# A graph network kernel: gathered rows as TensorE's weights in the third pass, and VectorE in place of GpSimd for splitting x

## The edit

In the third pass each float32 product takes the 128 gathered rows as weights and the one-hot as moving data, so the sums come out as channel by window in PSUM, and VectorE adds them from there. `turn_sums`, ScalarE's copy of the sums and their buffers and semaphores go. VectorE's loop is rotated: the first step stands ahead of it, and a turn holds steps 1 to 4, so that the last add of a group follows the first weights of the next. In the prologue the subtractions stand in VectorE's program, three blocks ahead of the index work, four in the midst and the rest behind it; GpSimd only loads.

```diff
@@ TensorE, third pass
-                pe.wait_ge(s_copied, c * SLOTS + (s + 3))
+                pe.wait_ge(p2.added, c * SLOTS + (s + 3))
                 for u in range(UNITS):
-                    o = u % TILES * TILE
-                    last = nc.tensor.matmul(psum[o:o + WIN, s % 2, 0:C], onehot[:, s, u, :], rows2[:, s, u, :],
-                                            start=(u < TILES), stop=(u >= UNITS - TILES), tile_position=(0, o))
+                    last = nc.tensor.matmul(psum[:, 6 + s % 2, 0:WIN], rows2[:, s, u, :], onehot[:, s, u, :],
+                                            start=(u == 0), stop=(u == UNITS - 1))
                 last.then_inc(p2.used, 1)
-            def turn_sums(c, s):
-                pe.wait_ge(s_copied, c * SLOTS + (s + 1 + SLOTS))
-                pe.wait_ge(p2.added, c * SLOTS + (s + 3))
-                pe.sem_inc(s_gate)
-                nc.tensor.matmul(psum[:, 6 + s % 2, 0:WIN], sums_sb[:, s % 2, :], stacked[0:TALL, :],
-                                 start=True, stop=True).then_inc(s_turned, 1)
...
                     weighted_sums(c, s)
                     look_up(c, s)
-                    turn_sums(c, s)
@@ ScalarE, third pass
                     copy_meta(b * (SLOTS * UNITS) + (s + AHEAD) * UNITS, s + AHEAD)
-                    act.wait_ge(p2.used, c * SLOTS + (s + 1 + SLOTS))
-                    act.wait_ge(s_turned, c * SLOTS + (s + 1))
-                    nc.scalar.activation(sums_sb[:, s % 2, :], psum[0:TALL, s % 2, 0:C], ACT.Copy).then_inc(s_copied, 1)
                     scale(c * SLOTS + (s + 2), (s + 1) % SLOTS)
@@ VectorE, third pass
             def add_sums(c, w, s):
-                dve.wait_ge(s_turned, c * SLOTS + (s + 3))
+                dve.wait_ge(p2.used, c * SLOTS + (s + 1 + SLOTS))
...
+            def step(c, b, s):
+                low_one_hot(c, s)
+                w = weigh(c, b, s + 1)
+                if s:
+                    add_sums(c, w, s - 1)
...
-                with dve.Fori(0, NB) as b:
-                    c = c0 + b
-                    for s in range(SLOTS):
-                        low_one_hot(c, s)
-                        w = weigh(c, b, s + 1)
-                        if s:
-                            add_sums(c, w, s - 1)
-                    add_sums(c, load_offset(b, SLOTS - 1), SLOTS - 1)
+                step(c0, 0, 0)
+                with dve.Fori(0, NB - 1) as b:
+                    for s in range(1, SLOTS + 1):
+                        step(c0 + b, b, s)
+                for s in range(1, SLOTS):
+                    step(c0 + (NB - 1), NB - 1, s)
+                add_sums(c0 + (NB - 1), load_offset(NB - 1, SLOTS - 1), SLOTS - 1)
@@ GpSimd, prologue
-            for b in range(NBLK + 1):
-                if b < NBLK:
-                    pool.wait_ge(s_xhi, b + 1)
-                    nc.gpsimd.tensor_tensor(x_in[b % XBUF], x_in[b % XBUF], part(0, b), ALU.subtract).then_inc(s_xr, 1)
-                if b:
-                    pool.wait_ge(s_xmid, b)
-                    nc.gpsimd.tensor_tensor(part(2, b - 1), x_in[(b - 1) % XBUF], part(1, b - 1), ALU.subtract)\
-                        .then_inc(s_split, 1)
-                    if b - 1 + XBUF < NBLK:
-                        pool.wait_ge(s_split, b)
-                        load_block(b - 1 + XBUF)
+            for b in range(XBUF, NBLK):
+                pool.wait_ge(s_split, b - XBUF + 1)
+                load_block(b)
@@ VectorE, prologue
+            def split_x(b):
+                if b < NBLK:
+                    dve.wait_ge(s_xhi, b + 1)
+                    nc.vector.tensor_tensor(x_in[b % XBUF], x_in[b % XBUF], part(0, b), ALU.subtract).then_inc(s_xr, 1)
+                if b:
+                    dve.wait_ge(s_xmid, b)
+                    nc.vector.tensor_tensor(part(2, b - 1), x_in[(b - 1) % XBUF], part(1, b - 1), ALU.subtract)\
+                        .then_inc(s_split, 1)
+            SPLIT_FIRST = 3
+            for b in range(SPLIT_FIRST):
+                split_x(b)
...
                     chain(nc.vector.tensor_scalar(capped, dst_rel, float(N - 1), None, ALU.min))
+                    for b in range(SPLIT_FIRST, NBLK // 2):
+                        split_x(b)
...
+            for b in range(NBLK // 2, NBLK + 1):
+                split_x(b)
             dve.wait_ge(s_pp, 1)
```

More of the change, by code:

```diff
@@ L230, in graph_kernel @@
         picked = scratch[:, o3:o3 + KEPT * NT].rearrange("p (u t) -> p u t", u=KEPT)
[L231 to L236, removed]
+        assert o3 + KEPT * NT <= 5 * BLK
         taken0 = [0]
@@ L403, in graph_kernel @@
         s_meta = sem("p2_kept_meta_ready")
-        s_copied = sem("p2_sums_copied")
         s_wt = sem("p2_weights_ready")
-        s_stack = sem("p2_stacked_identity")
-        s_turned = sem("p2_sums_turned")
         s_gathered = sems("p2_rows_gathered", SLOTS)
@@ L595, in load_block @@
                     pool.dma_start(x_in[b % XBUF][0:left, full, :], x[lo + full * P:N, :]).then_inc(s_xin[b % XBUF], 16)
-            def part(k, b):
-                return blk(x_parts[k][:, b * BLK:(b + 1) * BLK])
             for b in range(XBUF):
                 load_block(b)
-            for b in range(NBLK + 1):
-                if b < NBLK:
-                    pool.wait_ge(s_xhi, b + 1)
-                    nc.gpsimd.tensor_tensor(x_in[b % XBUF], x_in[b % XBUF], part(0, b), ALU.subtract).then_inc(s_xr, 1)
-                if b:
-                    pool.wait_ge(s_xmid, b)
-                    nc.gpsimd.tensor_tensor(part(2, b - 1), x_in[(b - 1) % XBUF], part(1, b - 1), ALU.subtract)\
-                        .then_inc(s_split, 1)
-                    if b - 1 + XBUF < NBLK:
-                        pool.wait_ge(s_split, b)
-                        load_block(b - 1 + XBUF)
+            for b in range(XBUF, NBLK):
+                pool.wait_ge(s_split, b - XBUF + 1)
+                load_block(b)
             pool.wait_ge(s_win, 1)
@@ L1096, in _ @@
             act.wait_ge(s_parts, 1)
-            act.sem_inc(s_copied, SLOTS)
             def copy_meta(at, m):
@@ L1147, in _, with part @@
             nc.vector.tensor_copy(counter, counter_i)
+            def part(k, b):
+                return blk(x_parts[k][:, b * BLK:(b + 1) * BLK])
+            def split_x(b):
[9 more added lines that the diff above has]
+                split_x(b)
             loads = sum(1 for c in range(CH) if min(FULL, (c + 1) * P) > c * P) + (REST > 0)
@@ L1570, in _ @@
             dve.wait_ge(s_s2c, NBLK)
-            nc.vector.tensor_tensor(stacked, ident[:, 0:WIN], ident[:, TILE:TILE + WIN], ALU.add).then_inc(s_stack, 1)
             dve.sem_inc(p2.added, SLOTS)
```

## The program it belongs to

```python
x = _layernorm(x + _L0_gnn_ref(x, W1, b1, W2, src, dst))   # (x1 - x2) * deg + segment_sum(x2[src], dst)
x = _layernorm(x + _L1_gnn_ref(x, (src, dst), ...))
# _L1_gnn_ref, cut:
ew   = sigmoid(gelu(concat(x[row], x[col]) @ mlp_w1 + mlp_b1) @ mlp_w2 + mlp_b2)[:, 0]
dinv = rsqrt(segment_sum(ew_with_loops, col))
norm = dinv[row] * ew * dinv[col]
out  = segment_sum((x @ conv_w)[row] * norm[:, None], col) + conv_b
```

## Where the time went without the edit

| | |
|---|---|
| time, median of two runs | 8437.46 us |
| profiled execution: its own time, its span | 8417.6 us, 8415.8 us |
| busy share of the span | PE 72%, PEld 62%, DVE 54%, ACT 39%, POOL 70% |
| granted clock, mean | 0.723 |
| granted clock by fortieths: slices 2 to 13, 16 to 32, 34 to 40 | 0.9 or more, 0.5, 0.7 to 0.9 |
| third pass, 7200 to 8000 us | 216 steps, so 3.70 us a step |
| in it, waits in total: ACT L1119 on PE L935, PE L935 on ACT L1107 | 274.0 us, 250.0 us |
| third pass, 7400 to 7600 us: busy of PE, DVE, ACT, POOL; clock | 137.28, 140.59, 121.11, 104.36 us; 0.89 |
| prologue, 40 to 75 us: busy of DVE, ACT, POOL | 34.92, 15.30, 31.45 us of 35 |

### One profiled run, no edit

The page is one execution under the profiler, slowest core; times in us unless marked ns, Lnnn a source line. Parts: engine busy times, 40 slices in busy tenths (PEclk is TensorE's granted clock), DMA queues, the critical chain, the costliest instruction groups (busy, mean ns, idle before and its releaser), DMA issues.

```text
span 8415.8 us, 220341 instructions
## 1 busy us (share of the span) xinstructions
PE 6049.0 (72%) x66486; PEld 5226.7 (62%) x66486; DVE 4514.3 (54%) x20344; ACT 3255.6 (39%) x9247; POOL 5895.8 (70%) x6108
## 2 busy tenths in 40 slices
PE   4999998888997666666666666666666656666665
PEld 4888887777886555555555555555555545556655
DVE  7777777777777333333333333333333357776677
ACT  3444444444445222222222222222222236665565
POOL 6777777777775777777777777777777755555554
PEclk7999999999998555555555555555555579898898
DMA  3222222222225444444444444444444466666665
GB/s 115 60 61 60 60 61 60 60 60 60 60 60 141 117 120 119 119 119 120 119 119 119 119 119 119 119 120 120 120 120 120 120 162 197 195 198 191 190 199 151
DMA packets 942732, 982.31 MB, mean 117 GB/s; under 512 B 295532, under 2 KB 789478, under 8 KB 942442
## 3 DMA queue, kind: packets, MB, share of 16 engines
q0 software_dynamic: 248592, 517.70, 23.6%
q1 hardware_dynamic: 353577, 294.08, 12.2%
q10 hardware_dynamic: 340530, 170.14, 7.4%
HBM read 782.42 MB, written 202.27 MB: 117 GB/s over the span
## 4 chain that ended last, share of the span: by engine, by line
POOL 48%; issue 25%; PE 11%; DVE 7%; ACT 6%; DMA 1%; DVEq 1%; POOLq 0%; ACTq 0%; SPq 0%
POOL arena L627 35%; POOL arena L639 12%; ACT arena L1107 5%; PE psum L935 4%; DVE arena L1592 2%; PE psum L805 2%; PE psum L755 2%; PE psum L923 1%; DMA arena<-in_x_dram,idx 1%; PE psum L741 1%; DVE arena L1249 1%; DVE arena L1323 1%; DVEq L1335 0%; ACT y_all L1040 0%; DVE acc L1155 0%
## 5 line engine op out<-in xcount | busy, mean ns | idle before, releaser
L627 POOL DMA_INDIRECT arena<-table,idx x4040 | 3849.1, 953 | 1717.4 <-issue 1127.9
L639 POOL DMA_INDIRECT arena<-in_x_dram,idx x1944 | 1888.3, 971 | 625.9 <-issue 604.4
L1005 ACT ACTIVATE arena<-psum 128x294 bf16<-128x294 f32 x2608 | 1086.9, 417 | 1323.4 <-PE psum L741 1190.5
L869 PE MATMUL psum<-ident,arena 128*40 128x128 f32 x3248 | 760.4, 415 | 1081.4 <-DVE arena L1249 1081.4
L1514 DVE TENSOR_TENSOR arena<-psum,arena 128x512 f32<-128x512 f32 x404 | 279.5, 692 | 2163.8 <-DMA arena<-table,idx 2151.8
L877 PE MATMUL psum<-arena 40*128 40x64 f32 x6464 | 1402.9, 408 | 0.2
L805 PE MATMUL psum<-arena,y_all 128*128 128x96 bf16 x15876 | 1390.8, 210 | 0.0
L877 PEld LDWEIGHTS psum<-arena 40*128 40x128 f32 x6464 | 1347.8, 317 | 43.9 <-ACT arena L1073 11.7
L805 PE MATMUL psum<-arena 128*128 128x96 bf16 x7938 | 1266.4, 211 | 0.0
L869 PEld LDWEIGHTS psum<-ident,arena 128*40 128x40 f32 x3248 | 437.5, 145 | 1281.5 <-issue 1129.7
L805 PEld LDWEIGHTS psum<-arena,y_all 128*128 128x128 bf16 x15876 | 1161.1, 101 | 38.0
(11 more groups left out here) (226 smaller groups left out, 8051.1 us busy)
## 6 DMA issues: line engine op xcount, KB each, us to landing
edge_rows<-arena ACTq DMA_DIRECT2D x404, 384.0 KB, 3.3
arena<-edge_rows SPq DMA_DIRECT2D x404, 384.0 KB
arena<-src_lo SPq DMA_DIRECT2D x406, 192.0 KB
arena<-table,idx POOLq DMA_INDIRECT x4040
arena<-in_x_dram,idx POOLq DMA_INDIRECT x1944
arena<-x_pad SPq DMA_DIRECT2D x162, 64.0 KB
x_part<-arena ACTq DMA_DIRECT2D x162, 64.0 KB
table<-arena SPq DMA_DIRECT2D x14, 672.0 KB, 4.9
```

What stands on the lines that cost most here:

```text
L627: pool.indirect_dma_start(out=place[:, s, u, :], out_offset=None, in_=table, in_offset=bass.IndirectOffsetOnAxis(idx[:, s, u:u + 1], 0)).t ...
L639: pool.indirect_dma_start(out=rows0[:, k % SLOTS0, u, :], out_offset=None, in_=x, in_offset=bass.IndirectOffsetOnAxis(idx0[:, q:q + 1], 0) ...
L869: last = nc.tensor.transpose(oh_psum(at % 2)[:, u * P:(u + 1) * P], onehot[:, at, u, :], ident[:, :])
L1005: nc.scalar.activation(cnt[:, half * HALF:(half + 1) * HALF, j * SPAN:(j + 1) * SPAN], psum[:, j % RING, 0:HALF * SPAN].rearrange("p (h d) ...
```

## Forecast, written ahead of the run

The third pass was taken to be bound by a ring over two steps, 6.7 us or 3.35 a step; at 3.40 with loop ends, 404 x 0.30 = 121 us saved, plus some 10 in the prologue: 8306 us, range 8225 to 8400.

## Timing with the edit

Change in run time: +5.4%.

The kernel became slower: 8891.4 us, the median of two runs (8886.81 and 8895.99), against 8437.46 us; ratio 1.0538, 95% interval 1.0493 to 1.0583. The profiled execution took 8886.81 us, its span is 8885.0 us, its mean granted clock 0.640 where it was 0.723.

What follows compares the result with a forecast made beforehand.

Steps and rivals of the forecast that it cites:

- the sixteen instructions of the sums: Third pass: 128 rows as weights make sixteen TensorE instructions take about 1.78 us, where they took 0.85.
- The half clock as the way in which it ends slower: Third pass: longer weight loads at half clock, TensorE 5.5 us a step, kernel about 9170 us; slower by over 2%: 0.07.
- The 0.98: Third pass: time in us that TensorE's look-up takes in each step, a term of the two-step sum.
- a step of 3.40: Third pass: predicted step in us with loop ends, 3.35 without; TensorE's own work in it is 2.8 us.
- a ring over two steps: Third pass: picking 1.77, scaling 1.84, sums 1.78, look-up 0.98, handovers 0.3; 6.7 us, or 3.35 a step.
- The ring in which ScalarE scales, TensorE sums and ScalarE copies: Third pass: scaling 1.84 us, sums 1.07, then the copy; sums start 3.38 us apart; the change removes it.
- Once in four steps VectorE also waits for the last sum: Third pass: VectorE waits before beginning the next group, which lifts the mean step from 3.38 to 3.70 us.
- The prologue saves some 10 us: Prologue: casts lose about 3 us each, other instructions some 15 together, against 28 subtractions of about 1 us on VectorE.
- The wait for blocks of x: Prologue: condition on the some 10 us saved, which holds unless VectorE stands waiting for blocks of x.

## Looking back

### Why the prediction was wrong

The forecast was 8306 us, 1.6% faster; the kernel took 8891.4, 5.4% slower (ratio 1.0538, 1.0493 to 1.0583).

The main cause: rows as weights put the whole third pass at 1.2 GHz and made TensorE its bound. In the changed kernel's trace TensorE is busy for 1200 of the 1200 us from 7000 to 8200, at a granted clock of 0.50; a step takes 4.87 us, 3.40 for the sums and 1.47 for the look-ups, where it took 3.70. With the weights' side alone put back (one-hots as weights, sums copied and turned; rotated loop and prologue as changed) the kernel took 8269.9 us, and the pass 1356 us in place of 1971. So this part by itself costs some 615 us, and hides a gain from the rest. Which of the differences in TensorE's work keeps the clock low no run separates.

Point by point:

- *With rows as weights, the sixteen instructions of the sums take 1.78 us a step.* This is the step that failed: a price at the high clock was set into a pass that then ran at half clock. It was read in the first pass, where the same shape stands among bf16 products at a granted clock of 0.94 to 0.99. In the third pass the sixteen took 3.40 us. The price by itself was right for the high clock: with two unused products of 512 columns added to each look-up the clock was 1.00, the sums took 1.80 us, and the kernel took 8380.4 us, 511 us less than the changed one with less work.
- *The half clock as the way in which it ends slower.* The mechanism was named, with 0.07 for slower, and its price was too high: 5.5 us a step and 9170 us. TensorE took 4.87 us a step: 3.40 for the sums, not twice 1.78, and 1.47 for the look-ups, not twice 0.98. The 0.98 runs to the end of the last look-up; from the first one's start to the start of the next product it was 0.82 us at the high clock (7513.09 to 7513.91 us in the trace before). Why it was thought so unlikely the prediction does not say; its sum takes TensorE at the high clock, 2.8 us in a step of 3.40. The pass does not hold that clock even where it begins with it: with a burst of unused products ahead of the loop the first two sums took 1.87 and 1.94 us, the fourth 3.60, and the clock was 0.50 from 6890 us to 8200, in a kernel of 8912.0 us. The Trainium skill's page "TensorE: Matmul & The Clock Gate" advises in "Why this matters for your kernels" to keep TensorE continuously busy to get to the high clock. Here the trace disagrees: TensorE was busy for 1200 of the 1200 us from 7000 to 8200, sums and look-ups with their weight loads, and its granted clock was 0.50, which is 1.2 GHz.
- *What stays is a ring over two steps of 6.7 us, 3.35 a step: VectorE picks weights, ScalarE scales, TensorE sums and looks up, and the look-up releases VectorE two steps on.* This could not be seen in the changed kernel, which TensorE bounds. At a clock of 1.00, with the two products added (0.43 us), the step was 3.55 us, or 7.1 for two steps, and its chain of waits went round that ring. An estimate without the two products is (7.1 - 0.43) / 2, 3.33 us.
- *The ring in which ScalarE scales, TensorE sums and ScalarE copies goes, and 121 us are saved with it.* The saving was put down to the wrong part. With VectorE's loop rotated alone, copy and turning product still in place, the kernel took 8287.1 us, ratio 0.9827 (0.981 to 0.9843): 146 us less. The step was 3.35 us with the old ring intact, against 3.33 by the estimate for the new one. By that estimate rows as weights had next to nothing left to bring even at the high clock.
- *Once in four steps VectorE also waits for the last sum, which lifts the step from 3.38 to 3.70 us.* This stall was less than half of the reason. The rest are steps at half clock, as the sums in two turns of the loop, of four steps each, show in the trace before (start us, us; the first turn from 7500.33 to 7516.91, the second from there to 7530.90):

```profile
7500.33 1.07 PE L935 MATMUL psum<-arena 128*40 128x128 f32 x16 [1.76 <-ACT arena L1107]
...
7503.72 1.94 PE L935 MATMUL psum<-arena 128*40 128x128 f32 x16 [0.59 <-ACT arena L1107]
...
7507.96 1.94 PE L935 MATMUL psum<-arena 128*40 128x128 f32 x16 [0.31 <-ACT arena L1107]
...
7512.09 1.07 PE L935 MATMUL psum<-arena 128*40 128x128 f32 x16 [0.20 <-ACT arena L1107]
...
7523.67 1.07 PE L935 MATMUL psum<-arena 128*40 128x128 f32 x16 [1.18 <-ACT arena L1107]
...
7526.94 1.07 PE L935 MATMUL psum<-arena 128*40 128x128 f32 x16 [1.06 <-ACT arena L1107]
...
7530.90 1.07 PE L935 MATMUL psum<-arena 128*40 128x128 f32 x16 [1.76 <-ACT arena L1107]
```

The first turn has two sums at half clock (1.94 us) and took 16.58 us, the second has none and took 13.99. From 7150 to 8050 us 35 of 59 turns took 14.0 us, 18 took 16.6, and six 14.5 to 14.7. With the rotated loop a turn takes 13.4 us (four steps of 3.35), and the granted clock rose from 0.89 to 1.00. So by an estimate from these the stall was worth 0.6 us a turn, some 63 us in 101 turns, and the half-clock steps, which went with it, some 85.
- *The prologue saves some 10 us.* The first pass began 7 us earlier (its first product at 120.4 us, 127.5 before), and VectorE's casts fell from 4092 to 730 ns once GpSimd no longer subtracted. The wait for blocks of x, which the prediction left as a condition, came: VectorE stood idle for 17.4 us ahead of these subtractions, until ScalarE had parts of x for it. The Trainium skill's page "SBUF — State Buffer", section "SBUF: two separate sides", has VectorE, in a two-port mode or with two inputs in SBUF, and GpSimd contend for one pair of ports, which one holds for a whole instruction while the other is blocked. The trace agrees as far as it goes: the median cast beside GpSimd took 5.05 us, and GpSimd's rounds of two subtractions and a load began some 5 us apart (46.62, 51.59 and 56.57 us). In the whole time the 7 us don't show: with the prologue's part alone the kernel took 8463.1 us, ratio 1.0035 (1.0022 to 1.0047), some 30 us slower, with a longer third pass (1535 us against 1498) at a lower granted clock (0.86 against 0.89), though nothing is changed there; 25 of 58 turns of its loop had two sums at half clock, where 18 of 59 had. With the rotated loop beside it, at 1.00, the ratio was 0.9823 (0.9807 to 0.984), against 0.9827 for the rotated loop alone. Why the older third pass had more of the lower clock in that run stays open.

### What to carry to other kernels

Take the price of a TensorE instruction together with the granted clock of the stretch where it will run, not that where it was measured: the same sums took 1.80 us and 3.40 us. A full TensorE is no sign of the high clock; look at PEclk, and where a pass stands between the levels, ask of each change to TensorE's work what the step costs at 1.2 GHz and whether it can then leave it. And where a change has two parts, ask which of them removes the wait: here the loop's order gave the whole gain, 146 us, and the new way of the sums cost four times as much, some 615.

### What the runs showed of the hardware that was not expected

TensorE stood at a granted clock of 0.50 in a pass of some 1970 us while it had hardly any idle time (busy for 1200 of the 1200 us from 7000 to 8200), and with more work it stood at 1.00: with two unused bf16 products of 512 columns added to each step, the step fell from 4.87 to 3.55 us. A burst of 160 products of 294 columns lifted the clock as well, but the steps that followed were back at 0.50 by the fourth. And with an edit of the prologue alone the third pass, which begins some 6700 us later and is unchanged in its code, stood at a clock of 0.86 in the one trace taken, where it was 0.89; all six runs of that kernel (8456 to 8472 us) were longer than the nine of the kernel before beside them (8425 to 8445 us).
